# One-hot tables by one scalar comparison per choice, and half of the normalised rows made in the attention before, in a four-layer transformer's second expert layer

## The diff under test

The four `xhat` buffers of the first half are allocated before the fifth sublayer's attention. VectorE fills them at the top of that attention's last step, ahead of its last output addition. In the expert stage's head it then works off the links of the second half in one piece, normalises units 4 to 7, and TensorE and SyncE no longer wait for units 0 to 3.

In the table building, VectorE's two comparisons of eight columns each by a broadcast `tensor_tensor` become one `tensor_scalar` for each column, with the value of the choice as a per-partition scalar. ScalarE still scales the block table's columns, now for five of eight; for the other three VectorE makes both scaled halves straight from the comparison with a second scalar. Per group VectorE goes from 5 instructions to 19, ScalarE keeps 6.

```diff
@@ narrow_attention, vector, between(step, place)
+                    if not over_keys and step == DUOS + LAG - 1 and place == 0:
+                        for u in range(EARLY_UNITS):
+                            unit_normed(core, core.early_xhat[u], u)
...
+EARLY_UNITS = UNITS // 2
+def unit_normed(core, out, u):
+    for t in range(UNIT):
+        at = u * UNIT + t
+        ins = core.nc.vector.tensor_scalar(out[:, t], core.x[:, at], core.mean[:, at:at + 1], core.rstd[:, at:at + 1],
+                                           ALU.subtract, ALU.mult)
+    return ins
@@ sparse_experts
-        xhat = [sb(f"xhat{n}", [P, UNIT, P]) for n in range(4)]
+        xhat = core.early_xhat
...
-        in_block = sb("in_block", [P, choices, BLOCKS], BF16)
+        in_block = sb("in_block", [P, UNITS * ACT_TILES, BLOCKS], BF16)
@@ sync
                 for u in range(UNITS):
-                    sp.wait_ge(xhat_ready, u + 1)
+                    if u >= EARLY_UNITS:
+                        sp.wait_ge(xhat_ready, u - EARLY_UNITS + 1)
@@ vector, the head
-                to_end = norm_links(core, dve, SECOND_HALF)
-                for u in range(UNITS):
-                    if u == UNITS // 2:
-                        some_links(to_end, NORM_LINKS)
-                    if u >= 4:
-                        dve.wait_ge(rows_stored[u % 4], DMA_INC)
-                        dve.wait_ge(xt_made, u - 3)
-                    for t in range(UNIT):
-                        at = u * UNIT + t
-                        ins = nc.vector.tensor_scalar(xhat[u % 4][:, t], core.x[:, at], core.mean[:, at:at + 1],
-                                                      core.rstd[:, at:at + 1], ALU.subtract, ALU.mult)
-                        if u < UNITS // 2:
-                            some_links(to_end, 1)
-                    ins.then_inc(xhat_ready, 1)
+                norm_scale(core, dve, SECOND_HALF)
+                for u in range(EARLY_UNITS, UNITS):
+                    dve.wait_ge(rows_stored[u % 4], DMA_INC)
+                    dve.wait_ge(xt_made, u - 3)
+                    unit_normed(core, xhat[u % 4], u).then_inc(xhat_ready, 1)
@@ vector, the tables
                 for q in range(UNITS):
-                    g = slice(8 * q, 8 * q + 8)
-                    nc.vector.tensor_tensor(in_block[:, g], w["route_iota"][:, 0:BLOCKS].unsqueeze(1).to_broadcast([P, 8, BLOCKS]),
-                                            split[:, 0, g].unsqueeze(2).to_broadcast([P, 8, BLOCKS]), ALU.is_equal).then_inc(hot_made, 1)
-                    nc.vector.tensor_tensor(row_hot[:, g], w["route_iota"][:].unsqueeze(1).to_broadcast([P, 8, P]),
-                                            split[:, 1, g].unsqueeze(2).to_broadcast([P, 8, P]), ALU.is_equal).then_inc(hot_made, 1)
-                    dve.wait_ge(hot_made, 2 * q + 1)
+                    for m in range(ACT_TILES):
+                        ins = nc.vector.tensor_scalar(in_block[:, q * ACT_TILES + m], w["route_iota"][:, 0:BLOCKS],
+                                                      split[:, 0, 8 * q + m:8 * q + m + 1], None, ALU.is_equal)
+                    ins.then_inc(block_found, 1)
+                    for m in range(8 * q, 8 * q + 8):
+                        nc.vector.tensor_scalar(row_hot[:, m], w["route_iota"][:], split[:, 1, m:m + 1], None, ALU.is_equal)
                     for m in range(8 * q + ACT_TILES, 8 * q + 8):
-                        ins = nc.vector.tensor_scalar(block_hot[:, m, 1], in_block[:, m], m % TILES + 1.0, None, ALU.mult)
-                    ins.then_inc(hot_tile, 1)
+                        k = m // TILES
+                        nc.vector.tensor_scalar(block_hot[:, m, 0], w["route_iota"][:, 0:BLOCKS], split[:, 0, m:m + 1],
+                                                w["route_p"][:, k:k + 1], ALU.is_equal, ALU.mult)
+                        ins = nc.vector.tensor_scalar(block_hot[:, m, 1], w["route_iota"][:, 0:BLOCKS], split[:, 0, m:m + 1],
+                                                      m % TILES + 1.0, ALU.is_equal, ALU.mult)
+                    ins.then_inc(hot_made, 1)
@@ scalar, the tables
-                    act.wait_ge(hot_made, 2 * q + 1)
-                    g, k = slice(8 * q, 8 * q + 8), 8 * q // TILES
-                    nc.scalar.activation(block_hot[:, g, 0], in_block[:, g], ACT.Copy, scale=w["route_p"][:, k:k + 1])
+                    act.wait_ge(block_found, q + 1)
+                    g, k = slice(8 * q, 8 * q + ACT_TILES), 8 * q // TILES
+                    nc.scalar.activation(block_hot[:, g, 0], in_block[:, q * ACT_TILES:(q + 1) * ACT_TILES], ACT.Copy,
+                                         scale=w["route_p"][:, k:k + 1])
...
@@ tensor, the head and the tables
-                        pe.wait_ge(xhat_ready, u + 1)
+                        if u >= EARLY_UNITS:
+                            pe.wait_ge(xhat_ready, u - EARLY_UNITS + 1)
...
-                    pe.wait_ge(hot_made, 2 * q + 2)
+                    pe.wait_ge(hot_made, q + 1)
                     pe.wait_ge(hot_act, q + 1)
-                    pe.wait_ge(hot_tile, q + 1)
@@ program
+            core.early_xhat = [core.sb(f"early_xhat{n}", [P, UNIT, P], F32, until_moe2) for n in range(EARLY_UNITS)]
             narrow_attention(core, "attn2", False, False)
```

More of the change, by code:

```diff
@@ L1711, in sparse_experts @@
         route, counted, ranked = sem("route"), sem("counted"), sem("ranked")
-        hot_made, hot_act, hot_tile, tabled, listed = (sem(n) for n in ("hot_made", "hot_act", "hot_tile", "tabled", "listed"))
+        block_found, hot_made, hot_act, tabled, listed = (sem(n) for n in ("block_found", "hot_made", "hot_act", "tabled", "listed"))
         known, leaned, weighted = sem("known"), sem("leaned"), sem("weighted")
@@ L1909, in _ @@
                 for q in range(UNITS):
-                    act.wait_ge(hot_made, 2 * q + 1)
-                    g, k = slice(8 * q, 8 * q + 8), 8 * q // TILES
-                    nc.scalar.activation(block_hot[:, g, 0], in_block[:, g], ACT.Copy, scale=w["route_p"][:, k:k + 1])
-                    for n in range(8 * q, 8 * q + ACT_TILES):
-                        ins = nc.scalar.activation(block_hot[:, n, 1], in_block[:, n], ACT.Copy, scale=n % TILES + 1.0)
+                    act.wait_ge(block_found, q + 1)
+                    g, k = slice(8 * q, 8 * q + ACT_TILES), 8 * q // TILES
+                    nc.scalar.activation(block_hot[:, g, 0], in_block[:, q * ACT_TILES:(q + 1) * ACT_TILES], ACT.Copy,
+                                         scale=w["route_p"][:, k:k + 1])
+                    for n in range(ACT_TILES):
+                        m = 8 * q + n
+                        ins = nc.scalar.activation(block_hot[:, m, 1], in_block[:, q * ACT_TILES + n], ACT.Copy, scale=m % TILES + 1.0)
                     ins.then_inc(hot_act, 1)
```

## The computation

```python
x = x + attention2(layernorm(x), ctx)          # the fifth sublayer
xn = layernorm(x)                              # the sixth begins
router_logits = jnp.einsum('bth,eh->bte', xn, router_w)
topk_values, topk_indices = jax.lax.top_k(router_logits, 2)
topk_weights = jax.nn.softmax(topk_values, axis=-1)
h1 = gelu(jnp.einsum('bth,efh->btef', xn, w1) + b1, approximate=False)
expert_outputs = jnp.einsum('btef,ehf->bteh', h1, w2) + b2
x = x + sum over the two choices of expert_outputs[choice] * topk_weights
```

## Baseline

| | |
|---|---|
| median of three runs | 1499.96 us |
| span of the profiled execution | 1589.0 us |
| PE busy over the span | 1336.9 us (84%) |
| DVE busy over the span | 1013.3 us (64%) |
| ACT busy over the span | 890.4 us (56%) |
| granted TensorE clock, mean | 0.909 |
| last drain of the attention, 885.0 to 901.5 us | PE busy 10.34 us, DVE 9.77 us |
| normalising and router logits, 901.5 to 916.5 us | PE 12.48 us, DVE 10.28 us, clock 0.68 |
| routing arithmetic, 916.5 to 928.4 us | PE 2.18 us, DVE 9.68 us |
| one-hot tables, 928.4 to 946.0 us | PE 11.55 us, DVE 16.63 us, ACT 12.29 us |
| expert blocks, 954.0 to 1108.0 us | PE 145.54 us, DVE 72.14 us |

### One profiled run, no edit

One profiled execution on the slowest core, in us unless ns is written; L12 is line 12 of the kernel. 1 busy time (PEld: TensorE's weight loads), 2 busy tenths in 40 slices (PEclk: granted clock), 3 DMA queues, 4 the chain that ended last, 5 costly groups with the idle time before them and its releaser, 6 DMA issues. The chain is left out here.

```text
span 1589.0 us, 43573 instructions
## 1 busy us (share of the span) xinstructions
PE 1336.9 (84%) x17143; PEld 1126.5 (71%) x17143; DVE 1013.3 (64%) x2619; ACT 890.4 (56%) x2064; POOL 569.6 (36%) x553
## 2 busy tenths in 40 slices
PE   7999999989999979972799749997377787878884
PEld 5888999867888968861455528996156576768784
DVE  7798997845344339979678784553467676543335
ACT  4666666534444449976466335663145555326674
POOL 3344334310000013323566316662723424254552
PEclk8999999999999999985999888999577878799997
DMA  6511100099980003400000102221101100012225
GB/s 191 180 33 28 39 20 3 3 140 146 175 101 1 1 19 118 125 9 0 25 19 16 55 6 61 71 71 57 48 25 31 39 27 27 19 45 74 75 69 177
DMA packets 148825, 94.13 MB, mean 59 GB/s; under 512 B 56240, under 2 KB 136624, under 8 KB 148112
## 3 DMA queue, kind: packets, MB, share of 16 engines
q1 hardware_dynamic: 139984, 73.51, 21.5%
q0 software_dynamic: 8640, 17.84, 3.7%
HBM read 51.32 MB, written 39.99 MB: 57 GB/s over the span
## 5 line engine op out<-in xcount | busy, mean ns | idle before, releaser
L1756 POOL DMA_INDIRECT moe_x_rows<-moe_rows,moe_source x71 | 87.3, 1230 | 92.3 <-DVE moe_source L1848 51.5
L439 POOL TENSOR_TENSOR wide_probs<-wide_probs,wide_key_mask 128x512 f32<-128x512 f32 x44 | 64.5, 1486 | 119.8 <-ACT wide_probs L623 119.8
L2464 DVE TENSOR_TENSOR moe_hidden<-banks,moe_gate 128x256 f32<-128x256 f32 x103 | 43.2, 424 | 89.8 <-ACT moe_gate L2661 62.7
L919 POOL TENSOR_TENSOR attn_col_bd<-attn_col_t,group_mask_sb 128x1024 f32<-128x1024 f32 x32 | 60.6, 1895 | 104.9 <-ACT attn_row_t L1150 104.9
L2273 POOL DMA_INDIRECT moe_results<-moe_y_rows,moe_until_blocks x71 | 68.8, 968 | 73.5 <-DVE moe_y_rows L2476 51.2
L889 POOL MEMSET attn_v_bd<- 128x576 f32 x2 | 1.2, 614 | 250.8 <-POOLq L168 250.8
L2076 POOL DMA_INDIRECT moe_rows<-moe_xhat,moe_slot x64 | 62.2, 972 | 66.8 <-DVE moe_slot L2401 48.7
L2661 ACT ACTIVATE moe_gate<-banks 128x256 f32<-128x256 f32 x103 | 40.2, 393 | 72.3 <-PE banks L2885 59.2
L2885 PE MATMUL banks<-moe_xb_t,moe_until_blocks 128*128 128x128 f32 x568 | 76.9, 279 | 0.1
L3280 ACT ACTIVATE moe_router<-banks,moe_rb_sb 128x512 f32<-128x512 f32 x64 | 41.4, 689 | 63.1 <-PE banks L3413 45.4
L2226 POOL DMA_INDIRECT moe_until_blocks<-moe_results,moe_slot x64 | 60.9, 952 | 43.5 <-POOLq L168 25.4
(11 more groups left out here) (464 smaller groups left out, 4380.1 us busy)
## 6 DMA issues: line engine op xcount, KB each, us to landing
moe_rows<-route_empty_sb SPq DMA_DIRECT2D x8, 2624.0 KB, 22.8
attn_ctx<-in_ctx_t SPq DMA_DIRECT2D x48, 128.0 KB, 2.1
moe_until_blocks<-moe_rows SPq DMA_DIRECT2D x71, 66.0 KB
moe_pack_sb<-in_moe_pack SPq DMA_DIRECT2D x8, 578.0 KB, 4.2
moe_results<-moe_y_rows SPq DMA_DIRECT2D x71, 64.0 KB, 1.5
moe_w_sb<-in_moe_w SPq DMA_DIRECT2D x2, 2048.0 KB, 7.2
moe_until_back<-moe_results SPq DMA_DIRECT2D x16, 256.0 KB, 6.0
moe_pack_sb<-in_moe_pack SPq DMA_DIRECT2D x9, 384.0 KB, 5.1
```

Of the source, the lines that this page charges most:

```text
L439: nc.gpsimd.tensor_tensor(some, some, keys, ALU.mult).then_inc(masked, 1)
L919: nc.gpsimd.tensor_tensor(col_bd[:], col_t[u.parity][:].unsqueeze(1).to_broadcast(shape), w["group_mask"][:].unsqueeze(2).to_broadcast(sha ...
L1756: nc.gpsimd.indirect_dma_start(x_rows[b % GATHERS][:], None, rows, bass.IndirectOffsetOnAxis(ap=source[:, b:b + 1], axis=0)).then_inc(gath ...
```

## Timing with the edit

Change in run time: +0.56%.

The changed kernel takes 1505.9 us (median of six runs, 1505.16 to 1511.24); the kernel before, run beside it, 1498.06 us. The ratio is 1.0056, with a 95% interval of 1.0036 to 1.0077: 5 to 12 us slower, 7.8 us by the medians. The time lies inside the predicted range of 1494 to 1506 us, at its upper edge. The profiled execution's span is 1503.6 us.

A forecast was written before the change was run, and what follows sets the result against it. Nothing overlaps with later work where the change acts, as the gathers wait for the slot table, with VectorE pacing the tables. Head -1.8 us plus tables +1.5 us is next to nothing: 1499 us, between 1494 and 1506 us.

The forecast's parts named there:

- What bounds the tables: Table building: VectorE, busy 16.63 of 17.60 us, sets the pace at 2.08 us per group; ScalarE's shorter share is off the path.
- The cost of a small comparison: Tables: 0.13 us for 128 columns, 0.10 for 72, 0.15 with two memory scalars; 2.3 us a group, +1.5 us over eight.
- The way to a slower kernel: Tables: comparison misses the multiplication's fast rate; 3.1 us a group, 8 us more, 1506 us; slower by over 1% 0.03.
- The head: Expert stage's head: TensorE's first transpose starts about 1.9 us earlier, early rows cost 0 to 0.3 us; gives back about 1.8 us.

## Looking back

### Why the prediction missed

- The outcome and its cause. No change that counts was predicted, 1499 us (1 us less than before), between 1494 and 1506 us. It became 0.56% slower (1505.9 against 1498.06 us). The main cause is the one-hot tables: with the new tables alone the kernel took 1506.38 us, 1.0055 times the kernel before, against 1.0056 for the whole change. VectorE took 3.12 us for each of eight groups of 19 small instructions where five had taken 2.08 us.
- What bounds the tables: right. VectorE was said to set their pace, and every instruction added to it to lie on the path. The stretch grew from 17.6 to 26.2 us with VectorE busy for 25.0 us of it, and with the new tables alone the first gather behind it came 8.6 us later.
- The cost of a small comparison: the step that failed. 2.3 us was predicted for a group of 19 instructions where 5 took 2.08 us, and +1.5 us over eight groups (the prediction's own terms give 1.7). A group took 3.12 us, eight of them 8.3 us more than before. The instruction was priced by going between two of the kernel before, a 264-column one with a scalar from memory (0.20 us from start to start) and a 72-column one with a constant (0.09 us), as if only the columns differed. They differ in fixed cost. With constants for all the scalars the same 19 instructions took 1.79 us and the kernel 1494.81 us; a scalar from memory adds 0.06 us to an instruction, two add 0.12 us, and 22 of them are the 1.3 us in a group, more than the 1.04 us by which it grew. With these sizes, which only the runs gave, the same two instructions lead to the measured ones: the 72-column constant one at 0.09 us, plus 0.06, is 0.15 us (measured 0.148), and the 264-column one less 136 columns at 0.26 ns is 0.165 us (measured 0.163).
- The way to a slower kernel: the right number by the wrong mechanism, which is luck. It said that the comparison would run at about a column per nanosecond and cost 3.1 us a group and 1506 us in all. The comparison runs fast: 56 more columns cost 0.015 us, about 0.26 ns for one. The Trainium skill, VectorE: DVE Perf Modes, section "The perf-mode tier table (the rule you actually need)", puts a bf16 `tensor_scalar` between SBUF buffers at four elements a cycle. With the clock of 0.96 GHz that the same page gives under "Specifications" this is an estimate of 0.26 ns a column, and the trace agrees. The same page's section on the TRN2 errata says that the extra latency is paid per instruction, so that many small tiles pay it many times. The trace agrees: of the 0.15 and 0.16 us of a comparison only 0.02 and 0.03 us are its columns.
- What the change gave up there: the instructions replaced were not slow. The two broadcast comparisons do 576 and 1024 columns in 0.75 and 1.22 us, about one nanosecond a column (448 more columns, 0.47 us), and a group has five instructions that pay a fixed cost where it now has nineteen. Most of the loss is in the narrow block table. From start to start the eight 128-column comparisons took 1.30 us where one broadcast took 1.13, but the eleven 72-column instructions took 1.82 us where one broadcast and three multiplications took 0.95.
- The head, where half of the rows are normalised ahead, in the attention: the second step that missed. 1.8 us less was predicted, with at most 0.3 us lost in the attention. With the early rows alone the kernel took 1.0005 times the time before (0.9989 to 1.0021), so its time shows no gain; the traces show a small one. The logits came 2.1 us sooner behind the last output addition, but that addition came 1.6 us later, so 0.5 us were left. Two things were mis-sized. VectorE's idle time of 4.28 us, into which the early rows were to fit, belonged to a trace in which TensorE's clock was low in the last matmuls (16 in 1.98 us); at the full clock (1.09 us) the wait is 3.40 us. And the sixteen normalisations took 5.2 us, not 4.2. Against that first trace the early rows saved 2.2 us, so what they are worth hangs on the clock in the last matmuls.
- Why 5.2 us. The first two took 0.78 and 0.90 us instead of 0.34 us. GpSimd was at work beside them, and each ended about 0.09 us behind the end of a GpSimd operation: at 896.50 and 897.31 us, the operations at 896.41 and 897.22 us. It was the same in the other two traces with early rows, while sixteen such rows in the head, with GpSimd idle, took 4.20 us. The Trainium skill, SBUF — State Buffer, section "Who interferes with whom", says that a VectorE instruction in a two-port mode and a GpSimd instruction take a shared pair of ports in turn, each for its whole length; by that rule such a row waits for GpSimd's end, and the trace agrees. No run here took GpSimd's work away, so it is not shown by itself.
- What stays open. TensorE's clock over the tables fell from 0.81 to 0.50 of full speed. The last eight matmuls went with it from 0.66 to 1.14 us, and the copy behind them waits 0.3 us longer, part of the 8.6 us. Behind the tables little can have come of it: from the first gather to the first added expert result it is 152.1 and 152.6 us in two traces with the old tables, 152.8 and 153.0 us in the two with the new ones. Also open is why the next attention behind that took 225 us in those first two traces and 216 us in the other two. The medians agree with the stages up to the gather: 8.6 us for the tables less 0.5 us for the early rows is 8.1 us, and 7.8 us was measured, with 5 to 12 us for its interval.

### What to carry to other kernels

Before one wide instruction is split into many narrow ones, price the narrow one from a row of its own kind: the same operation with the same number of scalars from memory, and taken from start to start. Here that was 0.15 and 0.16 us for 72 and 128 columns, where the broadcast `tensor_tensor` of eight pieces, at one nanosecond a column, took 0.08 and 0.14 us a piece. The narrower the pieces, the more the one wide instruction wins. And idle time that a trace shows on one engine can come from another engine's low clock: work that just fits into it is on the path when the clock is up.

### What the hardware did that was not expected

- A `tensor_scalar` of VectorE with one per-partition scalar from memory takes 0.057 us longer than with a constant, whether it has 72 or 128 bf16 columns (229 against 173 ns, 241 against 184 ns). With two scalars from memory it takes 0.117 us longer at 72 columns (289 against 172 ns).
- `is_equal` against a scalar runs as fast by columns as a multiplication, 0.26 ns a column in bf16: from start to start the comparison takes 0.148 us for 72 columns and 0.163 us for 128, the multiplication 0.20 us for 264.
- Two VectorE `tensor_scalar` on 128 f32 columns lasted 0.78 and 0.90 us instead of 0.34 us beside GpSimd operations, and each ended about 0.09 us behind the end of one.
- TensorE was granted 0.50 of full speed through the 26.2 us in which it did eight matmuls and three fillers every 3.1 us, and 0.81 over the 17.6 us in which it did the same every 2.1 us.
